# Top-k attention: where the unit outputs are normalised, and in what grouping they are turned back

## The chip, the cores and the metric

The kernel runs on the eight cores of one Trainium2 chip. Every core computes a part of the same network; cores do not wait for one another. The metric is the device time in microseconds of the slowest core. Each core has five engines that matter here, each working its own instructions in order: TensorE (PE; PEld is its weight load), VectorE (DVE), ScalarE (ACT), GpSimd (POOL) and SyncE (SP), which issues most DMAs. They are tied together by semaphores: an instruction may wait for a count and may add to one.

## The reference, cut to what matters

The network has four layers (L0 to L3), each with self or cross attention of 16 heads of 16 columns. The change lies in one of them, the top-k cross attention of layer L1:

```python
q = (h @ w_q + b_q).reshape(B, L, H, D)            # D = 16, H = 16, L = 1024
kv = (ctx @ w_kv + b_kv).reshape(B, Lc, 2, H, D)   # Lc = 154
scores = einsum('bqhd,bkhd->bhqk', q, k) / sqrt(D)
top_s, top_i = jax.lax.top_k(scores, 16)
attn = softmax(top_s)
o = einsum('bhqk,bhqkd->bqhd', attn, gathered v).reshape(B, L, C)
return o @ w_co + b_co
```

For every query and head the 16 largest of 154 scores are kept, turned into softmax weights, and applied to the values. The kernel gets this without a gather: it strikes the 16 largest scores out of a copy, takes exponentials of the scores and of the copy, and subtracts. The value matrices carry columns of ones, so the weighted sum delivers both the unnormalised output and the sum of weights. The division by that sum and the addition of the value bias come last. These last steps are what the change touches.

## The kernel before, in words

The program alternates token stages (projection, residual, norm, MLP, next projection) with attention stages. The top-k attention is the fourth of seven attention stages. Its work is cut into **8 units**: 4 groups of 4 heads, times 2 halves of the 1024 queries, in the order half 0 groups 0 to 3, half 1 groups 0 to 3. A unit has **8 tiles** k = 0 to 7; a tile is 128 queries and 2 heads, that is 128 x 308 scores. Two buffers exist of everything that belongs to a tile, so tile n+2 needs what tile n used.

The life of tile n:

- TensorE writes the scores (L1637). It waits until tile n-2's scores were read by ACT and DVE.
- VectorE strikes the 16 largest (L2016 to L2029): two MAX8 of the scores, two MATCH_REPLACE8 from the scores into a copy, two MAX8 and two MATCH_REPLACE8 on the copy. It waits for the scores (`max_full`) and, because the copy's buffer is used again, for `weight_ready` of tile n-2.
- GpSimd multiplies the two maxima by minus the scale (L1310, `negative_top`), which is the bias of both exponentials.
- ScalarE takes the exponentials of all scores (L1812, twice 128x154, `all_exponentials`) and, when the strike is over, of what is left (L1821, twice, `rest_exponentials`), which gives `weight_ready`.
- GpSimd subtracts the two (L1326, 128x308): these are the weights. In a loop turn k it first issues `negative_top` of the next tile, then possibly a piece of work for the next token stage (multiplying weights or biases by gates, L1249, L1254, L1261, or splitting queries, L645 to L651), then the subtraction.
- TensorE transposes the weights (L1654, L1655), ScalarE copies pairs of tiles out of PSUM (L1830, L1838), TensorE multiplies by the values (L1667, L1670, `pv`).

The life of a unit's output, p being the unit:

1. `raw(p)`: ScalarE copies the 128x512 output out of PSUM (L1712) at k = 4 of unit p+1.
2. `turn_raw(p)`: TensorE transposes it in four 128x128 pieces (L1589) into bank PS_MISC at k = 5. Queries now lie on partitions, and for each of 16 (query block, head) pairs there are 16 values and 16 copies of the sum.
3. `normalise(p)`: VectorE, after tile k = 7 of unit p+1, takes the reciprocal of 128x16 sums (L1877) and multiplies 128x256 values (L1879), both reading PSUM.
4. `turn_norm(p)`: TensorE transposes the result back in two pieces of 128x128 (L1597), at k = 0 of unit p+2.
5. `final(p)`: ScalarE adds the bias and writes `o_t` with two instructions of 64x256 (L1723), at k = 2 of unit p+2.

For the last units there is no later unit. After the last tile PE and ACT do `turn_norm(6)` and `final(6)` before the last `pv`, and `turn_raw(7)`, `normalise(7)`, `turn_norm(7)`, `final(7)` lie beside the next stage's projection (L736), whose first half needs the outputs of units 0 to 3 and whose second half needs all.

The order of the instructions of each engine is written out by hand in loops over p and k; no planner moves anything.

Of the kernel before, what the change touches and what calls it, by code (L numbers as in the profile page):

```python
# [282 lines left out]
def build_program(nc, ins, out):  # L283
# [3 lines left out]
    with ctx:  # L287
# [35 lines left out]
        minus_half = sb("minus_half", [P, 4])  # L323
        minus_scale = sb("minus_scale", [P, 2])

        WBYTES = (28 * 1024, 20 * 1024)
# [49 lines left out]

        sizes = [4 * HG * HD, 4 * HG, HG * 4 * 2, HG * 4 * 2, HG * 4 * 2, P // 2]
        o_norm, o_rsum, row_max, *neg_max, max_rows = carve(take(sum(sizes)), *sizes)
# [87 lines left out]
        scale_set = sem("scale_set")  # L466
        neg_top_ready = sem("neg_top_ready")
        max_link = sem("max_link")
# [823 lines left out]
        def s_ones(s):  # L1292
            return before(s, lambda a: a[0] != "topk")

        def pool_attention(pool, s):
            a = ATTENTION[s]
# [14 lines left out]

            pool.wait_ge(scale_set, 1)
# [195 lines left out]
        def last_outputs(pe, s):  # L1508

            p = halves(ATTENTION[s]) - 1  # L1510
            return lambda: turn_raw(pe, s, p, 0), lambda: turn_norm(pe, s, p)

# [65 lines left out]

        def turn_raw(pe, s, p, rows):

            a = ATTENTION[s]
            hb, rb = base(s, "half"), base(s, "maxrow")
            pe.wait_ge(raw_ready, hb + p + 1)
            if rows:
                pe.wait_ge(rows_ready, rb + p + rows)
            if p:
                pe.wait_ge(o_ready, hb + p)
            for t in range(a[3] // P):
                last = nc.tensor.transpose(ps[:, PS_MISC, t * P:(t + 1) * P], o_raw[:, t * P:(t + 1) * P], ident[:, :])  # L1589
            last.then_inc(raw_t_full, 1)  # L1590

        def turn_norm(pe, s, p):

            a = ATTENTION[s]
            pe.wait_ge(norm_ready, base(s, "half") + p + 1)
            for b in range(a[3] // (2 * P)):
                last = nc.tensor.transpose(ps[:, PS_MISC, b * P:(b + 1) * P], o_norm[:, 2 * b:2 * b + 2, :], ident[:, :])  # L1597
            last.then_inc(norm_t_full, 1)

# [20 lines left out]
        def pe_topk(pe, s):  # L1620
# [56 lines left out]
            for p in range(HV):  # L1677
                for k in range(8):
# [8 lines left out]
                    if k == 5 and p:  # L1687
                        turn_raw(pe, s, p - 1, 0)
# [12 lines left out]
        def act_o_copies(act, s):  # L1701
# [4 lines left out]
            def raw(p):  # L1706
# [5 lines left out]
                nc.scalar.activation(o_raw[:, 0:W], ps[:, PS_OUT, 0:W], ACT.Copy).then_inc(raw_ready, 1)  # L1712

            def final(p):
                u = unit(a, p)
                act.wait_ge(norm_t_full, hb + p + 1)
                c0 = first_query(a, p)
                for r in range(2):

                    rows = slice(64 * r, 64 * r + 64)  # L1720
                    dst = o_t[u % 2 * 64:u % 2 * 64 + 64, u // 2, c0:c0 + W].rearrange("p (b r t) -> p b r t", r=2, t=P)[:, :, r, :]
                    src = ps[rows, PS_MISC, 0:W // 2].rearrange("p (b t) -> p b t", t=P)
# [3 lines left out]
            return raw, final  # L1726

# [70 lines left out]

        def act_topk(act, s, raw, final):
            a = ATTENTION[s]  # L1800
# [40 lines left out]
            for p in range(HV):  # L1841
                for k in range(8):
# [25 lines left out]
        def dve_normalise(dve, s):  # L1868
# [3 lines left out]
            def normalise(p):  # L1872
                dve.wait_ge(raw_t_full, base(s, "topk") + p + 1)
                if p:
                    dve.wait_ge(norm_t_full, hb + p)
# [3 lines left out]
                nc.vector.tensor_tensor(o_norm[:, 0:T, :].rearrange("p t (j e) -> p (t j) e", j=HG), both[:, :, 0:HD],  # L1879
                                        o_rsum[:, 0:T * HG].unsqueeze(2).to_broadcast([P, T * HG, HD]), ALU.mult).then_inc(norm_ready, 1)  # L1880
# [116 lines left out]
        def dve_topk(dve, s, normalise):  # L1997
# [86 lines left out]
        def _(pool):  # L2084
            nc.gpsimd.memset(ones_row.bitcast(F32)[:, :], ONE_BF16_TWICE).then_inc(ones_row_ready, 1)
            nc.gpsimd.memset(ident[:, :], 0.0).then_inc(pool_link, 1)
            nc.gpsimd.memset(minus_half[:, :], -0.5).then_inc(pool_link, 1)
            nc.gpsimd.memset(minus_scale[:, :], -SCALE).then_inc(scale_set, 1)
            pool.wait_ge(pool_link, 2)
            nc.gpsimd.affine_select(out=ident[:, :], in_=ident[:, :], compare_op=ALU.not_equal, fill=1.0, base=0,  # L2090
# [254 lines left out]
def host_inputs(inputs):  # L2345
# [5 lines left out]
    for s, st in enumerate(TOKEN_STAGES):  # L2351
        if st["proj"]:
            w = a[st["proj"][0]]
            shared[st["proj"][0]] = on_partitions(w if ATTENTION[s - 1][0] == "topk" else of_blocks(w))
        if st["mlp"]:
# [15 lines left out]
    for (name, at), attention in zip(V_BIAS, ATTENTION):  # L2371
        if attention[0] == "topk":
            b = a[name][at:at + D].reshape(UNITS, 64).T
            v_bias.append(np.concatenate([b, b], axis=0))
        else:
            b = columns(of_blocks(a[name][at:at + D].reshape(D, 1)).reshape(-1))
            v_bias.append(np.concatenate([b, np.zeros_like(b)], axis=1))
    maps = []
# [33 lines left out]
```

## Time and profile before

| what | value |
| --- | --- |
| runs shown | 1009.53, 1026.64, 1016.76 us; median 1016.76 us |
| the profiled execution's own time | 1004.42 us |
| its span on the slowest core (core 3) | 1002.2 us |
| top-k stage, first to last strike on core 3 | from 520.7 us, 64 tiles |
| busy over the span | PE 84%, DVE 66%, ACT 49%, POOL 27% |
| busy from 640 to 660 us | DVE 19.59, ACT 17.51, PE 16.04, POOL 15.20 us of 20 |

The page gives shares over the whole span; the shares of the top-k stage are different, with DVE at 98% of a 20 us window. Times in the timeline are microseconds from the span's start. In the timeline a row "x2" merges two instructions of one kind, and its duration is from the first's start to the last's end. A bracket at a row's end tells how long the engine was idle before it and what ended that.

### The profile page before, as it was taken

Reading aid. Unit: us, or ns where it says so; the run is one execution under the profiler, and the core shown is the slowest. Engines: PE = TensorE matmul, PEld = TensorE weight load, DVE = VectorE, ACT = ScalarE, POOL = GpSimd, SP = SyncE. Lnnn points to the kernel's source line nnn. Section 1 sums busy time; section 2 is a strip of 40 time slices with the busy share of each in tenths; the row PEclk is TensorE's granted clock in tenths of the full one; section 3 lists DMA queues with packets and bytes.
Section 4 is the critical chain, followed back from the end, with each engine's and each line's share of the span. In section 5 each row is a group of like instructions: output and inputs, shape, how many; then the busy total and the mean of one; then the engine's idle time right before and its main releaser. Section 6 shows DMA issues by size and latency. Waiting matters only on the chain.

```text
span 1002.2 us, 15270 instructions; the slowest of 8 cores (991.8 to 1002.2 us)
## 1 busy us (share of the span) xinstructions
PE 837.0 (84%) x4936; PEld 418.7 (42%) x4936; DVE 665.3 (66%) x1872; ACT 488.5 (49%) x842; POOL 271.6 (27%) x389
## 2 busy tenths in 40 slices
PE   2899899899987889995778778789999889898577
PEld 1552222222242347654544444354646326333335
DVE  5998999899275862164879999954223787774341
ACT  1535566566832542163548888852112454257122
POOL 4511912600021430041126446733001122010130
PEclk9987999999996999996995676769999799799558
DMA  8457103000026400058132520000001521730210
GB/s 236 158 140 210 27 17 90 17 1 1 1 75 173 103 23 1 1 149 208 35 88 79 185 61 2 2 1 1 1 0 41 139 60 43 187 110 2 52 27 11
DMA packets 42228, 69.07 MB, mean 69 GB/s; under 512 B 10398, under 2 KB 30630, under 8 KB 41382
## 3 DMA queue, kind: packets, MB, share of 16 engines
q1 hardware_dynamic: 41326, 67.90, 24.9%
q8 instruction: 40, 0.66, 0.3%
q14 instruction: 38, 0.31, 0.1%
q10 hardware_dynamic: 824, 0.20, 0.1%
HBM read 51.54 MB, written 14.61 MB: 66 GB/s over the span
## 4 chain that ended last, share of the span: by engine, by line
PE 49%; DVE 23%; issue 11%; DMA 7%; ACT 4%; SPq 4%; POOL 2%; ACTq 0%; DVEq 0%; POOLq 0%
PE ps L760 9%; PE ps L736 7%; PE ps L1357 6%; PE ps L1427 5%; PE ps L1388 4%; DVE work L1934 4%; PE ps L1465 3%; PE ps L772 2%; DMA work<-work 2%; DVE work L1896 2%; DVE work L2016 2%; DVE work L1937 2%; PE ps L1436 2%; SPq L1124 2%; PE ps L1391 1%
## 5 line engine op out<-in xcount | busy, mean ns | idle before, releaser
L1775 ACT ACTIVATE work<-ps 128x1024 f32<-128x1024 f32 (+1 forms) x232 | 221.2, 982 | 165.5 <-PE ps L1388 57.5
L1934 DVE TENSOR_REDUCE work<-ps 128x1 f32<-128x512 f32 x320 | 204.4, 684 | 31.0 <-PE ps L1357 30.4
L660 POOL TENSOR_TENSOR work<-work,minus_half 128x2 f32<-128x2 f32 (+1 forms) x36 | 26.1, 725 | 379.2 <-DVE work L885 379.2
L1357 PE MATMUL ps<-work 96*128 96x512 bf16 x320 | 114.1, 416 | 7.7 <-DVE work L1934 5.7
L760 PE MATMUL ps<-work,weights 128*128 128x512 f32 (+1 forms) x224 | 92.6, 575 | 2.7 <-ACT work L801 2.7
L1937 DVE TENSOR_REDUCE work<-ps 128x2 f32<-128x308 f32 x144 | 59.5, 468 | 38.8 <-PE ps L1362 38.7
L911 DVE TENSOR_TENSOR x<-x,ps 128x512 f32<-128x512 f32 (+1 forms) x34 | 21.5, 633 | 95.0 <-PE ps L736 95.0
L772 PE MATMUL ps<-work,weights 128*128 128x512 f32 (+1 forms) x144 | 64.8, 601 | 10.7 <-ACT work L801 8.4
L1427 PE MATMUL ps<-work,v_ones 128*32 128x512 f32 x512 | 69.1, 611 | 3.9 <-DVE work L1896 3.5
L1388 PE MATMUL ps<-work 98*128 98x512 bf16 x256 | 70.0, 390 | 2.6 <-ACT work L1775 2.3
L1357 PEld LDWEIGHTS ps<-work 96*128 96x128 bf16 x320 | 27.9, 100 | 96.6 <-DVE work L1934 75.9
L651 POOL TENSOR_TENSOR work<-work 128x512 bf16<-128x512 f32 (+1 forms) x36 | 46.5, 1292 | 72.2 <-DVE work L873 72.2
L736 PE MATMUL ps<-weights,work 128*128 128x256 f32 x288 | 63.5, 381 | 2.5 <-ACTq L842 1.4
L760 PEld LDWEIGHTS ps<-work,weights 128*128 128x128 f32 x224 | 44.0, 197 | 49.0 <-issue 46.8
L1896 DVE STREAM_TRANSPOSE work<-ps 128x512 f32<-128x512 f32 (+1 forms) x40 | 26.3, 657 | 50.2 <-PE ps L1427 20.8
L736 PEld LDWEIGHTS ps<-weights,work 128*128 128x128 f32 x288 | 54.3, 190 | 12.2 <-ACTq L842 2.8
L1326 POOL TENSOR_TENSOR work<-work 128x308 f32<-128x308 f32 x64 | 53.5, 835 | 19.1 <-ACT work L1821 14.5
L801 ACT ACTIVATE work<-ps,mod 128x512 f32<-128x512 f32 (+1 forms) x30 | 21.3, 762 | 76.6 <-PE ps L700 64.6
L1362 PE MATMUL ps<-work 96*128 96x154 bf16 (+1 forms) x288 | 41.8, 268 | 14.9 <-DVE work L1937 5.5
L1637 PE MATMUL ps<-work 96*128 96x154 bf16 x128 | 24.3, 286 | 30.6 <-ACT work L1812 30.4
L1821 ACT ACTIVATE work<-work 128x154 f32<-128x154 f32 x128 | 46.6, 411 | 6.0 <-DVE work L2029 5.7
L1654 PE MATMUL ps<-ident,work 128*128 128x128 f32 x128 | 48.0, 384 | 1.7 <-POOL work L1326 1.5
(147 smaller groups left out, 1460.4 us busy)
## 6 DMA issues: line engine op xcount, KB each, us to landing
q_parts<-work SPq DMA_DIRECT2D x20, 384.0 KB, 2.8
work<-q_parts SPq DMA_DIRECT2D x37, 192.0 KB, 3.6
work<-q_parts SPq DMA_DIRECT2D x37, 128.0 KB, 3.4
k_parts<-work SPq DMA_DIRECT2D x12, 384.0 KB, 2.9
work<-k_parts SPq DMA_DIRECT2D x24, 192.0 KB, 3.6
work<-k_parts SPq DMA_DIRECT2D x24, 128.0 KB, 3.5
work<-q_parts SPq DMA_DIRECT2D x37, 64.0 KB, 3.3
weights<-in_L_xcond_w_ada SPq DMA_DIRECT2D x1, 2304.0 KB, 13.0
```

Source lines behind the costliest of these rows:

```text
L736: last = nc.tensor.matmul(ps[:, n % 4, at * D:(at + 1) * D], src, w[:, k, :], start=(k == 0), stop=(k == ks - 1))
L760: last = nc.tensor.matmul(ps[:, n % 4, 0:W], w[:, k, mm * P:(mm + 1) * P], xt[it["xt"] % 2][:, k, 0:W], start=(k == 0), stop=(k == KT - 1))
L772: last = nc.tensor.matmul(ps[:, n % 4, 0:wq], w[:, k, col:col + P], xt[it["xt"] % 2][:, k, 0:wq], start=(k == 0), stop=(k == KT - 1))
L1326: nc.gpsimd.tensor_tensor(tk_prob(k % 2), tk_exp(k % 2), tk_rest[k % 2], ALU.subtract).then_inc(prob_ready, 1)
L1357: last = nc.tensor.matmul(dst, qs[0:R_PAIRS, j, t * P:(t + 1) * P], k_cols(a, u, R_PAIRS, j, kh * CW, CW), start=True, stop=True)
L1388: last = nc.tensor.matmul(dst, k_cols(a, u, R_ALL, j, kt * P, P), qs[0:R_ALL, j, :], start=True, stop=True)
L1427: last = nc.tensor.matmul(out_bank[32 * j:32 * j + 32, :], v_ones[:, kt, u * HG + j, :], pr[:, j % 2 * CW:(j % 2 + 1) * CW], start=(kt == ...
L1654: nc.tensor.transpose(ps[:, PS_EXP + t % 2, j * P:(j + 1) * P], pr[:, 0:P], ident[:, :])
L1775: nc.scalar.activation(dst, src, ACT.Exp, scale=SCALE).then_inc(exp_done, 1)
L1821: last = nc.scalar.activation(tk_rest[b2][:, b, :], tk_left(b2)[:, b, :], ACT.Exp, bias=neg_top[b2][:, b:b + 1], scale=SCALE)
L1934: ins_ = nc.vector.tensor_reduce(rows_max[:, j, t, kh:kh + 1], src, AX.X, ALU.max)
L1937: ins_ = nc.vector.tensor_reduce(negs[:, jp * 2:jp * 2 + 2, t], src[:, 0:2 * S].rearrange("p (a s) -> p a s", a=2), AX.X, ALU.max, negate= ...
```

## The change

Four things change in the top-k stage:

- **Copy.** ScalarE gets a new 128x512 copy `turned_raw(p)` of the transposed output from PSUM to SBUF (GpSimd does not read PSUM in this program), at k = 6 of unit p+1, for units 0 to 6.
- **Normalising.** For units 0 to 6 GpSimd does it from that copy: `pow` of the 128x16 sums with exponent -1, then the 128x256 product. It stands behind the subtraction of tile k = 6 of unit p+1 and ahead of `negative_top` of the tile after next. VectorE keeps only unit 7.
- **Pairs.** The normalised output now has room for two units beside each other; `turn_norm` runs once for two units with four transposes, at k = 2 of units 3, 5, 7 and at the end, and `final` adds the bias with one 128x512 instruction for two units, at k = 3 and at the end. The column order of the values of a pair changes, so the host lays the projection's weights and the value biases out like those of the other stages.
- **End.** `turn_norm(6)` and `final(6)` ahead of the last products disappear, since unit 6 is turned back with unit 7.

```diff
@@ pool_attention
+            def normalise(p):
+                hb = base(s, "half")
+                pool.wait_ge(raw_copied, p + 1)
+                if p >= 2 and p % 2 == 0:
+                    pool.wait_ge(norm_t_full, hb + p)
+                heads = o_pair.rearrange("p (c e) -> p c e", e=2 * HD)
+                nc.gpsimd.tensor_tensor(o_rsum, heads[:, :, HD], minus_one[:, :], ALU.pow).then_inc(rsum_ready, 1)
+                pool.wait_ge(rsum_ready, hb + p + 1)
+                nc.gpsimd.tensor_tensor(normed_heads(p), heads[:, :, 0:HD], o_rsum.unsqueeze(2).to_broadcast([P, 4 * HG, HD]), ALU.mult)\
+                    .then_inc(norm_ready, 1)
...
                     nc.gpsimd.tensor_tensor(tk_prob(k % 2), tk_exp(k % 2), tk_rest[k % 2], ALU.subtract).then_inc(prob_ready, 1)
+                    if k == 6 and p:
+                        normalise(p - 1)
@@ turn_raw
             if p:
-                pe.wait_ge(o_ready, hb + p)
+                pe.wait_ge(raw_copied, p)
+                pe.wait_ge(o_ready, hb + p - p % 2)
@@ turn_norm
-            for b in range(a[3] // (2 * P)):
-                last = nc.tensor.transpose(ps[:, PS_MISC, b * P:(b + 1) * P], o_norm[:, 2 * b:2 * b + 2, :], ident[:, :])
-            last.then_inc(norm_t_full, 1)
+            for t in range(a[3] // P):
+                last = nc.tensor.transpose(ps[:, PS_MISC, t * P:(t + 1) * P], o_norm[:, t, :], ident[:, :])
+            last.then_inc(norm_t_full, 2)
@@ pe_topk
-                    if k == 0 and p >= 2:
+                    if k == 2 and p >= 3 and p % 2:
                         turn_norm(pe, s, p - 2)
             turn(HV - 1, 7)
-            turn_norm(pe, s, HV - 2)
             pv(HV - 1, 2)
@@ act_o_copies
+            def turned_raw(p):
+                act.wait_ge(raw_t_full, base(s, "topk") + p + 1)
+                if p:
+                    act.wait_ge(norm_ready, hb + p)
+                nc.scalar.activation(o_pair[:, 0:W], ps[:, PS_MISC, 0:W], ACT.Copy).then_inc(raw_copied, 1)
...
-                for r in range(2):
...
-                    last = nc.scalar.activation(dst, src, ACT.Identity, bias=v_bias[rows, vb, u:u + 1])
-                last.then_inc(o_ready, 1)
+                nc.scalar.activation(o_t[:, u // 2, c0:c0 + W], ps[:, PS_MISC, 0:W], ACT.Identity, bias=v_bias[:, vb, u // 2:u // 2 + 1])\
+                    .then_inc(o_ready, 2)
@@ act_topk
-                    if k == 2 and p >= 2:
+                    if k == 6 and p:
+                        turned_raw(p - 1)
+                    if k == 3 and p >= 3 and p % 2:
                         final(p - 2)
             rest_exponentials(HV - 1, 7)
-            final(HV - 2)
@@ dve_topk
                     strike(p, k)
-                    if k == 7 and p:
-                        normalise(p - 1)
             normalise(halves(a) - 1)
```

How GpSimd's instructions stand from tile k = 6 of a unit to the next `negative_top`, here in unit 5, where each tile also has a piece of gating. Before (L1310 is `negative_top`, L1254 the gating, L1326 the subtraction):

```order
L1310 TENSOR_TENSOR work<-work,minus_scale 128x2 [waits top_ready]
L1254 TENSOR_TENSOR weights<-weights,branch_gate 128x256 [waits lin_free3,w_loaded0,lin_free2,branch_loaded]
L1326 TENSOR_TENSOR work<-work 128x308 [waits weight_ready,turn_full]
L1310 TENSOR_TENSOR work<-work,minus_scale 128x2 [waits top_ready]
L1254 TENSOR_TENSOR weights<-weights,branch_gate 128x256 [waits lin_free3,w_loaded0,lin_free2,branch_loaded]
```

In the changed kernel (L1315 is `negative_top`, L1255 the gating, L1343 the subtraction, L1324 and L1326 the new pair):

```order
L1315 TENSOR_TENSOR work<-work,minus_scale 128x2 [waits top_ready]
L1255 TENSOR_TENSOR weights<-weights,branch_gate 128x256 [waits lin_free3,w_loaded0,lin_free2,branch_loaded]
L1343 TENSOR_TENSOR work<-work 128x308 [waits weight_ready,turn_full]
L1324 TENSOR_TENSOR work<-work,minus_one 128x16 [waits norm_t_full,raw_copied]
L1326 TENSOR_TENSOR work<-work 128x16x16 [waits rsum_ready]
L1315 TENSOR_TENSOR work<-work,minus_scale 128x2 [waits top_ready]
```

Two instructions have come between the subtraction of tile 6 and the `negative_top` of the next unit's tile 0; the subtraction of tile 7 stands behind both.

ScalarE at the end of the stage. Before (L1821 the rest exponentials, L1723 `final`, L1838 and L1830 the copies of turned weights, L1712 `raw`):

```order
L1821 ACTIVATE work<-work 128x154 [waits top_ready]
L1821 ACTIVATE work<-work 128x154
L1723 ACTIVATE o_t<-ps,small 64x2x128 [waits norm_t_full]
L1723 ACTIVATE o_t<-ps,small 64x2x128
L1838 ACTIVATE work<-ps 26x512 [waits pv_done,turn_full]
L1830 ACTIVATE work<-ps 128x512 [waits pv_done,turn_full]
L1838 ACTIVATE work<-ps 26x512 [waits pv_done,turn_full]
L1712 ACTIVATE work<-ps 128x512 [waits raw_t_full,pv_done]
```

In the changed kernel (L1838 the rest exponentials, L1855 and L1847 the copies, L1729 `raw`, L1740 `final`):

```order
L1838 ACTIVATE work<-work 128x154 [waits top_ready]
L1838 ACTIVATE work<-work 128x154
L1855 ACTIVATE work<-ps 26x512 [waits pv_done,turn_full]
L1847 ACTIVATE work<-ps 128x512 [waits pv_done,turn_full]
L1855 ACTIVATE work<-ps 26x512 [waits pv_done,turn_full]
L1729 ACTIVATE work<-ps 128x512 [waits raw_t_full,pv_done]
L1740 ACTIVATE o_t<-ps,small 128x512 [waits norm_t_full]
```

`final` of unit 6 no longer stands between the last exponentials and the copies for the last products.

## Rows read from the trace of the kernel before

**Rows 1.** Cores: span of the slowest core, and the mean granted TensorE clock.

```profile
core 3: 1002.2 us, clock 0.874
...
die 1 (median of its cores): 998.8 us, clock 0.871
```

**Rows 2.** Windows: length, then busy PE, PEld, DVE, ACT, POOL, clock, DMA.

```profile
600.00:620.00 20.00, 15.52 (x126) 8.81 (x124) 19.71 (x112) 17.73 (x50) 10.45 (x21) 0.66 0.01 2
...
640.00:660.00 20.00, 16.04 (x130) 9.33 (x129) 19.59 (x111) 17.51 (x50) 15.20 (x27) 0.67 0.01 2
```

**Rows 3.** Waits, 520 to 663 us: who waited for whom, total, times, longest.

```profile
POOL work L1310 <- DVE work L2017: 41.1, 55, 3.4
...
POOL work L1326 <- ACT work L1821: 14.5, 31, 1.1
...
DVE work L2016 <- PE ps L1637: 3.9, 1, 3.9
```

**Rows 4.** One line: VectorE's reciprocals, duration min/median/max in ns.

```profile
L1877 DVE RECIPROCAL work<-ps x8: 246/248/258, 555.0 to 671.4; 128x16 f32<-128x16 f32 x8
```

**Rows 5.** GpSimd's groups by form, whole span: count, busy us, mean ns.

```profile
L660 POOL TENSOR_TENSOR work<-work,minus_half 128x2 f32<-128x2 f32 x32 | 23.6, 739 | 322.0 <-DVE work L885 322.0
L1254 POOL TENSOR_TENSOR weights<-weights,branch_gate 128x256 f32<-128x256 f32 x32 | 22.8, 733 | 7.2 <-DMA weights<-in_L_xcond_w_qkv 7.2
L1310 POOL TENSOR_TENSOR work<-work,minus_scale 128x2 f32<-128x2 f32 x64 | 12.2, 191 | 42.0 <-DVE work L2017 41.1 <-ACT work L1821 0.6
...
L660 POOL TENSOR_TENSOR work<-work,minus_half 128x1 f32<-128x1 f32 x4 | 2.5, 615 | 57.1 <-DVE work L885 57.1
...
L1282 POOL TENSOR_TENSOR weights<-weights 128x16 f32<-128x16 f32 x2 | 0.4, 217 | 0.2
```

**Rows 6.** Timeline across a unit's end: start, duration, engine, line.

```profile
605.50 0.67 ACT L1812 ACTIVATE work<-ps,work 128x154 f32<-128x154 f32 x2 [0.18 <-DVE work L2021]
605.65 1.06 PE L1589 MATMUL ps<-ident,work 128*128 128x128 f32 x4
...
606.47 0.74 ACT L1821 ACTIVATE work<-work 128x154 f32<-128x154 f32 x2 [0.29 <-DVE work L2029]
...
607.35 0.84 POOL L1326 TENSOR_TENSOR work<-work 128x308 f32<-128x308 f32 x1 [0.19 <-ACT work L1821]
...
608.45 0.25 DVE L1877 RECIPROCAL work<-ps 128x16 f32<-128x16 f32 x1
...
609.07 0.32 DVE L2016 MAX8 work<-ps 128x8 f32<-128x154 f32 x1
...
609.70 0.19 POOL L1310 TENSOR_TENSOR work<-work,minus_scale 128x2 f32<-128x2 f32 x1 [1.51 <-DVE work L2017]
...
610.33 0.67 ACT L1812 ACTIVATE work<-ps,work 128x154 f32<-128x154 f32 x2 [0.49 <-DVE work L2021]
...
611.17 0.32 DVE L2016 MAX8 work<-ps 128x8 f32<-128x154 f32 x1
...
611.29 0.74 ACT L1821 ACTIVATE work<-work 128x154 f32<-128x154 f32 x2 [0.29 <-DVE work L2029]
...
613.28 0.32 DVE L2016 MAX8 work<-ps 128x8 f32<-128x154 f32 x1
```

**Rows 7.** Timeline of the stage's end.

```profile
661.74 0.74 ACT L1821 ACTIVATE work<-work 128x154 f32<-128x154 f32 x2
...
662.62 0.83 POOL L1326 TENSOR_TENSOR work<-work 128x308 f32<-128x308 f32 x1 [1.58 <-PE ps L1655]
...
664.00 0.38 PE L1597 MATMUL ps<-ident,work 128*128 128x128 f32 x2
664.42 0.95 ACT L1723 ACTIVATE o_t<-ps,small 64x256 f32<-64x256 f32 x2 [1.94 <-PE ps L1597]
665.40 0.59 ACT L1838 ACTIVATE work<-ps 26x512 f32<-26x512 f32 x1
665.89 0.57 ACT L1830 ACTIVATE work<-ps 128x512 f32<-128x512 f32 x1
```

More of the change, by code:

```diff
@@ L324, in build_program @@
         minus_scale = sb("minus_scale", [P, 2])
+        minus_one = sb("minus_one", [P, 4 * HG])
         WBYTES = (28 * 1024, 20 * 1024)
@@ L375, in build_program @@
         xrest = carve(take(2 * CW), CW, CW)
[L377 removed]
+        sizes = [4 * 2 * HG * HD, 4 * HG, HG * 4 * 2, HG * 4 * 2, HG * 4 * 2, P // 2]
         o_norm, o_rsum, row_max, *neg_max, max_rows = carve(take(sum(sizes)), *sizes)
@@ L466, in build_program @@
         scale_set = sem("scale_set")
-        neg_top_ready = sem("neg_top_ready")
+        neg_top_ready, raw_copied = sem("neg_top_ready"), sem("raw_copied")
         max_link = sem("max_link")
@@ L1293, in s_ones, with normed_heads @@
             return before(s, lambda a: a[0] != "topk")
+        def normed_heads(p):
+            return o_norm.rearrange("p t (j r e) -> p (t j) r e", j=HG, r=2)[:, :, p % 2, :]
         def pool_attention(pool, s):
@@ L1510, in last_outputs @@
             p = halves(ATTENTION[s]) - 1
-            return lambda: turn_raw(pe, s, p, 0), lambda: turn_norm(pe, s, p)
+            return lambda: turn_raw(pe, s, p), lambda: turn_norm(pe, s, p)
         def token_banks_free(pe, s):
@@ L1577, in pe_short, with turn_raw @@
             return ()
-        def turn_raw(pe, s, p, rows):
+        def turn_raw(pe, s, p):
             a = ATTENTION[s]
-            hb, rb = base(s, "half"), base(s, "maxrow")
+            hb = base(s, "half")
             pe.wait_ge(raw_ready, hb + p + 1)
-            if rows:
-                pe.wait_ge(rows_ready, rb + p + rows)
             if p:
-                pe.wait_ge(o_ready, hb + p)
+                pe.wait_ge(raw_copied, p)
+                pe.wait_ge(o_ready, hb + p - p % 2)
             for t in range(a[3] // P):
@@ L1687, in pe_topk @@
                     if k == 5 and p:
-                        turn_raw(pe, s, p - 1, 0)
+                        turn_raw(pe, s, p - 1)
                     if k % 2 == 0 and k >= 4:
@@ L1712, in raw @@
                 nc.scalar.activation(o_raw[:, 0:W], ps[:, PS_OUT, 0:W], ACT.Copy).then_inc(raw_ready, 1)
+            def turned_raw(p):
[3 more added lines that the diff above has]
+                nc.scalar.activation(o_pair[:, 0:W], ps[:, PS_MISC, 0:W], ACT.Copy).then_inc(raw_copied, 1)
             def final(p):
-                u = unit(a, p)
+                u, c0 = unit(a, p), first_query(a, p)
                 act.wait_ge(norm_t_full, hb + p + 1)
-                c0 = first_query(a, p)
-                for r in range(2):
-                    rows = slice(64 * r, 64 * r + 64)
-                    dst = o_t[u % 2 * 64:u % 2 * 64 + 64, u // 2, c0:c0 + W].rearrange("p (b r t) -> p b r t", r=2, t=P)[:, :, r, :]
-                    src = ps[rows, PS_MISC, 0:W // 2].rearrange("p (b t) -> p b t", t=P)
-                    last = nc.scalar.activation(dst, src, ACT.Identity, bias=v_bias[rows, vb, u:u + 1])
-                last.then_inc(o_ready, 1)
-            return raw, final
+                nc.scalar.activation(o_t[:, u // 2, c0:c0 + W], ps[:, PS_MISC, 0:W], ACT.Identity, bias=v_bias[:, vb, u // 2:u // 2 + 1])\
+                    .then_inc(o_ready, 2)
+            return raw, turned_raw, final
         def act_add_bias(act, s):
@@ L1797, in act_attention, with act_topk @@
             final(HV - 1)
-        def act_topk(act, s, raw, final):
+        def act_topk(act, s, raw, turned_raw, final):
             a = ATTENTION[s]
@@ L1873, in normalise @@
                 dve.wait_ge(raw_t_full, base(s, "topk") + p + 1)
-                if p:
-                    dve.wait_ge(norm_t_full, hb + p)
+                dve.wait_ge(norm_t_full, hb + p - 1)
                 both = ps[:, PS_MISC, 0:T * P].rearrange("p (c e) -> p c e", e=2 * HD)
@@ L2088, in _ @@
             nc.gpsimd.memset(minus_scale[:, :], -SCALE).then_inc(scale_set, 1)
+            nc.gpsimd.memset(minus_one[:, :], -1.0).then_inc(scale_set, 1)
             pool.wait_ge(pool_link, 2)
@@ L2353, in host_inputs @@
             w = a[st["proj"][0]]
-            shared[st["proj"][0]] = on_partitions(w if ATTENTION[s - 1][0] == "topk" else of_blocks(w))
+            shared[st["proj"][0]] = on_partitions(of_blocks(w))
         if st["mlp"]:
@@ L2371, in host_inputs @@
     for (name, at), attention in zip(V_BIAS, ATTENTION):
[L2372 to L2377, printed above, removed]
+        b = columns(of_blocks(a[name][at:at + D].reshape(D, 1)).reshape(-1))
+        v_bias.append(np.concatenate([b, np.zeros_like(b)], axis=1))
     maps = []
```

4 lines of the change are left out of this document (2 added, 2 removed).

## The prediction

> **What bounds the kernel now.** I read the cores first: core 3 is the slowest, 1002.2 us of span in an execution of 1004.42 us, and the median core of the other die lies 3.4 us below [rows 1], so no die is disturbed and core 3 can be read for all. Then the windows of the top-k stage: VectorE is busy 19.6 to 19.7 of 20 us, ScalarE 17.5 to 17.7, TensorE 15.5 to 16.0 at a granted clock of 0.66 (a mix of 1.2 and 2.4 GHz stretches), GpSimd 10 to 15 [rows 2]. The waits say the same: VectorE lost 3.9 us once, at the start; GpSimd waits 41 us for VectorE's maxima and 14.5 us for ScalarE [rows 3]. So VectorE sets the stage, one tile per 2.10 us (609.07 to 611.17) [rows 6], and the others have slack, GpSimd most on average. What matters is not that average but the slack in the place where the new work is put. The end of the stage is another matter: there the strikes are over and the chain goes through ScalarE, GpSimd and TensorE [rows 7].
>
> **VectorE's gain.** Normalising starts at 608.45 and the next strike at 609.07: 0.62 us [rows 6], of which the reciprocal is 0.25 [rows 4]. There are eight of these; the eighth stays on VectorE, and the seventh came after the last strike. Six lie ahead of it: 6 x 0.62 = **3.7 us gained**, if the strikes keep their pace.
>
> **What GpSimd's two instructions cost.** The product of 128x256 is priced by the gating product of the same size, 0.73 us [rows 5]; its stride and broadcast may add a little. The `pow` of 128x16 is the unknown. The trace has pow of one column at 0.615 us and of two columns at 0.739, while a product of two columns takes 0.191 and an add of sixteen 0.217 [rows 5]. So pow has a cost per column of some 0.124 us, and 0.615 + 15 x 0.124 = 2.5 us. Bounds: from below 0.74, if more columns cost no more than in other operations; from above 16 columns at 0.37 each (half of the two-column row) = 5.9 us. I take 2.5, since the difference of the two rows is the only thing that shows what a further column of this operation costs. The Trainium skill (GPSIMD Engine Reference, section 3.1) gives elementwise work of two inputs about 2.6 cycles per element at 1.2 GHz, which for 14 more columns adds 0.03 us to 0.74, an estimate; by it the sum below would be negative.
>
> **Where they stand.** With `pow` 2.5, product 0.73 and about 0.1 for each hand-over, GpSimd is taken for 3.4 us. The place is one of the worst: before, after the subtraction of tile 6 (607.35 to 608.19) it idled 1.51 us until `negative_top` of the next unit's tile 0 [rows 6]. Queued behind the new pair are that `negative_top` and tile 7's subtraction. ScalarE's exponentials wait for the first, and its rest exponentials stand behind those; the strike two tiles on waits for these (`weight_ready`), and for scores that wait for the exponentials.
>
> Worked out on [rows 6], unit boundary at 608.45 without VectorE's normalising:
> - TensorE's raw transposes end at 605.65 + 1.06 = 606.71. ScalarE's new copy (priced by its copy of the same size, 0.57 [rows 7]) runs to about 607.3, so tile 6's rest exponentials move from 606.47 to 607.3, and the subtraction from 607.35 to about 608.1. It ends at 608.95.
> - pow 609.05 to 611.55, product to 612.4, `negative_top` to 612.65.
> - exponentials of tile 0 from 612.75, rest exponentials behind them 0.6 later, done about 614.05.
> - The strike of tile 2 would start at 608.45 + 2 x 2.10 = 612.65 and starts at 614.15: **1.5 us late**.
>
> Where the clock is at its upper level the transposes end earlier and the copy delays nothing: 0.9. In two of the units (5 and 6) a gating piece of 0.73 stands ahead of tile 6's subtraction: up to 0.7 more. Mean 1.3; six boundaries count for VectorE: 6 x 1.3 = **7.8 us lost**. A stall starts once pow is over about 1.0 us (1.6 without the late copy), and the gain is eaten at about 1.6.
>
> **Copy and final on ScalarE.** Per two units: 2 x 0.57 for the new copies, 0.57 for one 128x512 bias in place of 2 x 0.95 [rows 7]: 1.71 against 1.90, nothing on balance. What hides it is the 2.3 us that ScalarE idles per 20 [rows 2]; without it each copy would cost its 0.57.
>
> **Turning pairs.** TensorE's four transposes take 1.06 us at the lower clock [rows 6] where two took half; the number over two units is the same, but they now come together at k = 2, which already has scores, turned weights and `pv`, and `final` waits for them at k = 3, ahead of tile 3's rest exponentials. At the lower clock that makes the turn some 0.5 to 1 us too long; at the upper clock nothing. Bounds 0 and 1.06 + 0.57 = 1.6; three places (units 3, 5, 7), 0.7 each: **2 us lost**.
>
> **The end.** Before, ScalarE ended its rest exponentials at 662.48, idled 1.94 us for `turn_norm(6)`, did `final(6)` to 665.37, and only then the copies for the last products [rows 7]. Without it the copy of the last turned tile could start once that tile is turned, at about 664.15 instead of 665.89: 1.7 us gained. But GpSimd's seventh `pow` and product now stand ahead of the last subtraction, which starts at 662.62 with GpSimd having idled 1.58 us [rows 7]: 3.4 - 1.6 = 1.8 later, plus up to 0.4 by the copy. Together **+0.3**. After that `turn_norm(7)` is two transposes longer and `final(7)` 0.38 shorter: zero.
>
> **Sum:** -3.7 + 7.8 + 2 + 0.3 = **+6.4 us**, 0.6%. Against the profiled execution's 1004.42 that is 1010.8. That execution is faster than all runs shown, whose median is 1016.76 with one run 1.7% above the lowest; the mean of the two lower ones is 1013.1. I put the sum on that: **1020 us**.
>
> **The rivals.**
> - *pow is cheap per column* (0.75 us): GpSimd's block is 1.7 us, 1.5 of it idle before; no strike waits for it. -3.7 + 2 at the turned pairs, and at the end -1.7 + 0.5: -2.9, so 1010. For it: the fixed part of pow is most of the two rows, and an add grows by only some 2 ns per column. Against it: two rows of one operation that differ by 0.124 us for one column. This is how it would go by the rule in the Trainium skill (GPSIMD Engine Reference, section 3.1).
> - *Worse than forecast, past 2%:* pow at 5.9 us. Each of the six stalls grows by 3.4 and so does the end: 6.4 + 24 = +30, so 1043. It decides from about 4.5 us of pow on (6.4 + 7 x 2 = 20). For it: the exponent and values are others than in the trace's rows, and the columns lie 32 elements apart. Against: nothing in the rows grows that fast.
> - *TensorE becomes the bound.* Its work per unit barely changes and VectorE's goes from 17.4 to 16.8; at the lower clock TensorE's 16 of 20 us would stretch close to that. Then the gain of 3.7 is lost, with 2 us more at the pairs, whatever pow costs: +2 to +5, 1017. Against it: the clock rises when TensorE is pressed, as its mean of 0.66 rather than 0.5 shows [rows 2].
> - *The change doesn't act*, since something else holds the strikes: 1013. VectorE's 98% [rows 2] speaks against that.
>
> **How the numbers follow.** Chances: forecast 0.57, cheap pow 0.20, TensorE 0.10, dear pow 0.08, no effect 0.05. Forecast's own range: mean stall 0.8 to 1.9, pairs 0 to 4.9: about 0 to +13, 1013 to 1026. The range of the whole has to take in cheap pow and the scatter of the runs shown (1009.5 to 1016.8 without the highest), and leaves dear pow out: **1006 to 1034**. A measurement of this kernel can tell about 2% from no change, 20 us. Slower by more than that takes dear pow: 0.08. Faster by more has no mechanism, since all that could be gained is 3.7 + 1.7 = 5.4 us: 0.02 for scatter. Within 2%: 0.90.
>
> **What the changed profile would show.** VectorE: no reciprocal but one, and gaps of 1 to 2 us before the strike of tile 2 (and now and then 3) of each unit, with ScalarE's rest exponentials or TensorE's scores as releaser. GpSimd: seven pow of 128x16 near 2.5 us; near 0.8 the first rival holds, near 6 the second. Strikes of tiles 4 or 5 in units 3, 5, 7 late by under 1 us. At the end no idle ScalarE before a `final`, but a last subtraction 2 us later after the last strike. The forecast is wrong if pow is not linear in the columns, or if ScalarE catches up what a late `negative_top` costs.

## The result: 1.7% slower, and what the profile after shows

The changed kernel took 1031.44 us in the median of five runs (1025.49 to 1033.91), the kernel before 1016.76 us in five. The ratio of the runs in which no die was slowed down is 1.0172, 95% interval 1.0115 to 1.0228: slower without doubt, but whether by more than 2% is open. The forecast was 1020 us with a range of 1006 to 1034: the direction and the chain at the unit boundaries were right, the sizes of several terms were not. The sum gave +6.4 us; the ratio stands for +17, the two medians lie 14.7 apart.

What the stage costs can be read far more sharply than the whole. On each core I take two distances from the timeline: **strikes**, from the first MAX8 of tile 0 to the end of the last strike, and **end**, from there to the end of the last raw copy. Before, the eight cores agree on 140.8 to 140.9 us and 7.6 to 8.2. After, they show 155.0 to 156.5 and 9.4. With means of 140.85 and 7.83 against 155.70 and 9.38 that is 14.9 + 1.5 = 16.4 us, nearly all of the 17. So the rest of the program is not where the time went.

Cores of the changed kernel, span and mean granted TensorE clock. The rows answer to [rows 1]:

```profile
core 3: 1009.0 us, clock 0.868
core 4: 1024.9 us, clock 0.851
```

Core 4 is the slowest, but its strikes took 155.0 us, less than core 3's 156.1; its surplus lies behind the stage: 350.8 us from there to its end against 336.5 on core 3, at a granted clock of 0.82 against 0.90 from 690 to 1009 us. I read core 3, as before.

Windows of core 3 (length, busy PE, PEld, DVE, ACT, POOL, clock, DMA), against [rows 2]:

```profile
600.00:620.00 20.00, 15.49 (x122) 8.15 (x120) 18.34 (x105) 15.91 (x46) 12.74 (x22) 0.67 0.00 1
...
640.00:660.00 20.00, 15.19 (x120) 7.81 (x119) 17.61 (x98) 15.39 (x45) 17.49 (x27) 0.67 0.01 2
```

VectorE has fallen from 19.6 to 17.6 busy us of 20 (640 to 660), although it was relieved of work: it waits. No engine is full. GpSimd rose to 17.5 in the second window and is not full either.

Waits of core 3 in the stage (who waited for whom, total, times, longest), against [rows 3]:

```profile
POOL work L1315 <- DVE work L2034: 21.8, 32, 3.4
DVE work L2033 <- ACT work L1838: 17.4, 17, 1.9
ACT work L1829 <- POOL work L1315: 16.2, 8, 2.6
```

Two rows are new. VectorE's strikes wait 17.4 us for ScalarE's rest exponentials, and ScalarE's exponentials wait 16.2 us for GpSimd's `negative_top`. GpSimd's own waiting for VectorE's maxima halved, from 41.1 to 21.8: that was the slack. The new instructions on GpSimd (duration min/median/max in ns):

```profile
L1324 POOL TENSOR_TENSOR work<-work,minus_one x7: 2898/2907/2912, 550.8 to 673.1; 128x16 f32<-128x16 f32 x7
L1326 POOL TENSOR_TENSOR work<-work x7: 618/619/620, 553.8 to 676.1; 128x256 f32<-128x256 f32 x7
```

`pow` takes 2.91 us instead of the 2.5 forecast, the product 0.62 instead of 0.73. One unit boundary of core 3, in the order of time; it answers to [rows 6]:

```profile
609.53 0.84 POOL L1343 TENSOR_TENSOR work<-work 128x308 f32<-128x308 f32 x1 [0.64 <-ACT work L1838]
...
610.19 0.31 DVE L2033 MAX8 work<-ps 128x8 f32<-128x154 f32 x1
610.33 2.91 POOL L1324 TENSOR_TENSOR work<-work,minus_one 128x16 f32<-128x16 f32 x1
...
613.31 0.62 POOL L1326 TENSOR_TENSOR work<-work 128x256 f32<-128x256 f32 x1
...
613.89 0.19 POOL L1315 TENSOR_TENSOR work<-work,minus_scale 128x2 f32<-128x2 f32 x1
...
614.11 0.67 ACT L1829 ACTIVATE work<-ps,work 128x154 f32<-128x154 f32 x2 [2.54 <-POOL work L1315]
614.67 0.73 ACT L1838 ACTIVATE work<-work 128x154 f32<-128x154 f32 x2
...
615.65 0.33 DVE L2033 MAX8 work<-ps 128x8 f32<-128x154 f32 x1 [1.19 <-ACT work L1838]
...
618.18 0.33 DVE L2033 MAX8 work<-ps 128x8 f32<-128x154 f32 x1 [0.33 <-ACT work L1838]
```

Tile 0 starts at 610.19. Its `negative_top`, which in [rows 6] ended 0.8 after the strike's start, ends at 614.08, 3.1 late; the exponentials, the rest exponentials and then tile 2's strike follow in a chain, each released by the one ahead. The strike of tile 2, due two pitches of 2.10 after 610.19, at 614.39, starts at 615.65. This is one of the cheap boundaries: TensorE's transposes of the weights took 0.27 to 0.33 us each from 608.2 to 611.1 and the granted clock read 1.00 from 611 to 614 us, its upper level (2.4 GHz). Then TensorE had nothing to do for 3.84 us, and its next transposes took 0.42 us. And there is a second loss one strike later, 0.33 us at 618.18: ScalarE has not caught up.

The stage's end on core 3, against [rows 7]:

```profile
673.10 2.91 POOL L1324 TENSOR_TENSOR work<-work,minus_one 128x16 f32<-128x16 f32 x1
...
676.67 0.83 POOL L1343 TENSOR_TENSOR work<-work 128x308 f32<-128x308 f32 x1
677.55 0.48 PE L1672 MATMUL ps<-ident,work 128*128 128x128 f32 x1 [3.70 <-POOL work L1343]
...
677.82 0.42 PE L1673 MATMUL ps<-ident,work 128*26 128x128 f32 x1
...
678.71 0.60 ACT L1847 ACTIVATE work<-ps 128x512 f32<-128x512 f32 x1 [4.42 <-PE ps L1673]
```

Nobody waits for `final(6)` any more, but the last subtraction could have started at 673.8, when the rest exponentials ended (673.09 + 0.74), and starts at 676.67; TensorE idles 3.70 us, and then transposes at 0.42 us a piece. The kernel before took 0.27 in the same place:

```profile
663.67 0.27 PE L1655 MATMUL ps<-ident,work 128*26 128x128 f32 x1
```

### The profile page after: what moved, and what is told of

It is laid out like the page before. It is cut to its first block, busy times and chain, and to the rows that moved or that the text cites. A ratio compares the mean times of both kernels' runs of the same rounds, so it can differ in the third digit from the quotient of the medians.

```text
span 1024.9 us, 15273 instructions; the slowest of 8 cores (1007.7 to 1024.9 us)
## 1 busy us (share of the span) xinstructions
PE 857.0 (84%) x4936; PEld 426.6 (42%) x4936; DVE 663.5 (65%) x1858; ACT 485.7 (47%) x837; POOL 296.4 (29%) x404
## 4 chain that ended last, share of the span: by engine, by line
PE 55%; DVE 17%; issue 7%; DMA 6%; POOL 5%; ACT 5%; SPq 4%; ACTq 0%; POOLq 0%; DVEq 0%
PE ps L761 9%; PE ps L737 8%; PE ps L1376 6%; PE ps L1446 5%; DVE work L1951 4%; PE ps L1407 4%; PE ps L1484 3%; PE ps L773 3%; POOL work L1324 2%; PE ps L1455 2%; DVE work L1913 2%; DVE work L1954 2%; SPq L1125 2%; PE ps L1672 2%; SPq L1091 2%
## 5 line engine op out<-in xcount | busy, mean ns | idle before, releaser
L1376 PE MATMUL ps<-work 96*128 96x512 bf16 x320 | 116.4, 423 | 5.5 <-DVE work L1951 4.7
L761 PE MATMUL ps<-work,weights 128*128 128x512 f32 (+1 forms) x224 | 92.7, 575 | 2.7 <-ACT work L802 2.7
L773 PE MATMUL ps<-work,weights 128*128 128x512 f32 (+1 forms) x144 | 68.1, 627 | 9.6 <-ACT work L802 7.3
L1343 POOL TENSOR_TENSOR work<-work 128x308 f32<-128x308 f32 x64 | 53.6, 837 | 32.7 <-ACT work L1838 30.9
L1829 ACT ACTIVATE work<-ps,work 128x154 f32<-128x154 f32 x128 | 41.9, 377 | 23.4 <-POOL work L1315 15.9
```

The source lines that it names most:

```text
L761: last = nc.tensor.matmul(ps[:, n % 4, 0:W], w[:, k, mm * P:(mm + 1) * P], xt[it["xt"] % 2][:, k, 0:W], start=(k == 0), stop=(k == KT - 1))
L773: last = nc.tensor.matmul(ps[:, n % 4, 0:wq], w[:, k, col:col + P], xt[it["xt"] % 2][:, k, 0:wq], start=(k == 0), stop=(k == KT - 1))
L1376: last = nc.tensor.matmul(dst, qs[0:R_PAIRS, j, t * P:(t + 1) * P], k_cols(a, u, R_PAIRS, j, kh * CW, CW), start=True, stop=True)
```

## Experiments

The first eight kernels ran with one profile each, beside a run of the kernel before (1006.41 us); after_early and the two timed ones ran together later, beside 23 runs of it (median 1017.61). The two distances, smallest and largest of the eight cores, in us:

| kernel | strikes | end |
| --- | --- | --- |
| before | 140.8 to 140.9 | 7.6 to 8.2 |
| the change | 155.0 to 156.5 | 9.4 |
| no_pow | 141.0 to 142.0 | 6.2 to 6.7 |
| two_pow | 170.9 to 173.9 | 12.4 |
| split_pow | 142.2 to 142.8 | 5.6 to 6.2 |
| pairs_only | 145.7 to 145.8 | 5.2 to 5.8 |
| pairs_early | 141.0 to 141.1 | 5.2 to 6.1 |
| after_early | 150.5 to 152.4 | 8.3 to 9.4 |
| end_only | 140.9 | 5.2 to 6.6 |
| recip_best | 138.1 to 138.5 | 5.6 to 6.6 |

**What does pow cost the stage?** The same instruction stream with a product in its place; the outputs of seven units are then not divided by their sums:

```diff
-  nc.gpsimd.tensor_tensor(o_rsum, heads[:, :, HD], minus_one[:, :], ALU.pow).then_inc(rsum_ready, 1)
+  nc.gpsimd.tensor_tensor(o_rsum, heads[:, :, HD], minus_one[:, :], ALU.mult).then_inc(rsum_ready, 1)
```

> The changed kernel with the pow of 128x16 replaced by a product of the same size on GpSimd (the outputs of seven units are then not divided by the sum). Measure: first strike to end of last strike on a core, 140.8 to 140.9 us before and 155.0 to 156.5 in the changed kernel. Theory A (the pow of 2.9 us holds negative_top back and each unit boundary loses 1.7 to 2.9 us, 13.3 in all; turning pairs costs another 7.0, in units 3, 5 and 7): GpSimd's block falls from 3.5 to 0.9 us, boundary stalls vanish, the pair stalls stay: 142 to 144 us. From the end of the last strike to the end of the last raw copy 9.4 falls to 6 to 6.5. Rival B (the new copy on ScalarE, waiting for TensorE's raw transposes, makes the boundary stall, whatever pow costs): 150 us or more. Rival C (pair stalls are only a consequence of the late products): 138 to 139 us.

Measured: 141.5 us in the mean, just below the 142 to 144 of theory A, and far from B and C. `pow` alone accounts for 14.2 of the 14.9 us by which the strikes grew; that is more than the boundary stalls, since the pair stalls shrank as well. The copy on ScalarE is innocent: rival B falls. What VectorE still waited for in this kernel (core 3):

```profile
DVE work L2033 <- ACT work L1838: 4.4, 5, 1.4
```

4.4 us instead of 17.4, at the pairs and up to three strikes behind them. So the 3.7 us gained on VectorE are lost again there, even without `pow`.

**Is it one for one?** A second pow ahead of the product:

```diff
+  nc.gpsimd.tensor_tensor(o_rsum, heads[:, :, HD], minus_one[:, :], ALU.pow).then_inc(extra_pow, 1)
+  pool.wait_ge(extra_pow, p + 1)
   nc.gpsimd.tensor_tensor(o_rsum, heads[:, :, HD], minus_one[:, :], ALU.pow).then_inc(rsum_ready, 1)
```

> The changed kernel with the pow of 128x16 done twice in a row for each unit (the second overwrites the first with the same). First strike to last strike's end was 155.0 to 156.5 us. Theory A (beyond the slack GpSimd's block is on the path of every unit boundary, one for one): 7 more pows of 2.9 us, six of which lie ahead of a strike: 155.8 + 6 x 2.9 = 173 us, and the end (last strike to end of last raw copy) 9.4 + 2.9 = 12.3. Rival E (the stall is bounded by ScalarE's or TensorE's queue and catches up within the unit): 160 us or less.

Measured: 172.9 us in the mean, and 12.4 at the end. Both numbers are theory A's, and rival E falls. ScalarE's wait for `negative_top` doubled from 16.2 us (core 3):

```profile
ACT work L1832 <- POOL work L1316: 33.4, 7, 5.6
```

Once the block is longer than the slack, every further microsecond of it is a microsecond of the stage, at six boundaries and at the end.

**Is it GpSimd's load or the length of the block?** Four pows of 4 columns, spread over four tiles, which is more work than one of 16; the product stands by itself behind tile 2, so the pairs are turned at k = 3 and biased at k = 4 (not shown):

```diff
-                    if k == 6 and p:
-                        normalise(p - 1)
+                    if k >= 6 and p:
+                        pow_piece(p - 1, k - 6)
+                    if k < 2 and p >= 2:
+                        pow_piece(p - 2, k + 2)
+                    if k == 2 and p >= 2:
+                        normalise(p - 2)
...
```

> The changed kernel with the pow of 16 columns as four of 4 columns (1.02 us each by the widths measured, 4.1 in all), one behind the subtraction of each of the tiles 6, 7, 0 and 1, the product behind that of tile 2; four transposes at k = 3 and final at k = 4. GpSimd is busy 1.2 us longer per unit than in the changed kernel. Theory A (the length of the one block against the slack of 1.9 us decides, not GpSimd's sum): the boundary stalls fall from 13.3 to 3 us or less; 139 to 145 us from first strike to last strike's end. Rival F (GpSimd's added busy time decides): 155.8 + 7 = 163 us or at least no less than 155. The end: two pieces of 1.02 and no product ahead of the last subtraction, 9.4 - 1.5 = 7.9 or less.

Measured: 142.6 us, end 5.9 in the mean. Rival F falls: GpSimd does 1.2 us more per unit and the strikes take 13 us less. The edit also moves the pairs, but the gaps tell the two apart: before the strikes of tiles 2 to 4 of units 2 to 7, where the changed kernel lost 13.3 us, this one lost 2.0 (means of eight cores). Some 11 us are therefore the splitting's; moving the pairs alone left the gaps before tiles 2 and 3 nearly as they were (after_early, below). VectorE's waits for the rest exponentials in this kernel (core 3):

```profile
DVE work L2046 <- ACT work L1850: 3.8, 8, 0.9
```

The gaps lie mostly in units 5 to 7, where from tile 3 of unit 5 on each tile also has a piece of 0.73 us for the next token stage, and beside it even a `pow` of 1.0 us seems not to fit; leaving those pieces out was not tried. Its strikes still take 1.7 us longer than before; only its end is shorter.

**What does pow cost by width?** Instructions behind GpSimd's last one, otherwise the kernel before. `pw_in` holds 3.0 everywhere, `pw_exp` -1:

```diff
+            for w in (1, 2, 4, 8, 16):
+                nc.gpsimd.tensor_tensor(pw_out[:, at:at + w], pw_in[:, at:at + w], pw_exp[:, 0:w], ALU.pow).then_inc(pw_link, 1)
+                at += w
+            nc.gpsimd.tensor_tensor(pw_out[:, 32:48], pw_in.rearrange("p (a b) -> p a b", b=8)[:, :, 0], pw_exp[:, :], ALU.pow).then_inc(pw_link, 1)
+            nc.gpsimd.tensor_tensor(pw_out[:, 48:64], pw_in[:, 0:16], pw_in[:, 16:32], ALU.pow).then_inc(pw_link, 1)
+            nc.gpsimd.tensor_tensor(pw_out[:, 64:80], pw_in[:, 0:16], pw_exp[:, :], ALU.mult).then_inc(pw_link, 1)
```

> The kernel before, with additional instructions on GpSimd after its last one: pow of 1, 2, 4, 8 and 16 columns beside each other with exponent -1, of 16 columns that lie 8 apart, of 16 with the value 3.0 as exponent, and a product of 16 columns. Linear theory (a fixed part and a part per column): 0.6, 0.75, 1.05, 1.7 and 2.9 us, 0.155 per column. Rival (the exponent -1 or the stride made it dearer than the 2.5 forecast from exponent -0.5): 16 columns beside each other stay at or below 2.5, and 8 apart or another exponent differ by 0.3 or more. Product of 16: 0.2.

GpSimd's groups by form (count, busy us, mean ns; core 6, and no core differs by more than 6 ns):

```profile
L2117 POOL TENSOR_TENSOR pw_out<-pw_in,pw_exp 128x16 f32<-128x16 f32 x1 | 2.9, 2907 | 0.0
L2118 POOL TENSOR_TENSOR pw_out<-pw_in 128x16 f32<-128x16 f32 x1 | 2.9, 2900 | 0.0
L2115 POOL TENSOR_TENSOR pw_out<-pw_in,pw_exp 128x16 f32<-128x16 f32 x1 | 2.9, 2895 | 0.0
...
L2115 POOL TENSOR_TENSOR pw_out<-pw_in,pw_exp 128x8 f32<-128x8 f32 x1 | 1.6, 1635 | 0.0
...
L2115 POOL TENSOR_TENSOR pw_out<-pw_in,pw_exp 128x4 f32<-128x4 f32 x1 | 1.0, 1017 | 0.0
...
L2115 POOL TENSOR_TENSOR pw_out<-pw_in,pw_exp 128x2 f32<-128x2 f32 x1 | 0.7, 699 | 0.0
L2115 POOL TENSOR_TENSOR pw_out<-pw_in,pw_exp 128x1 f32<-128x1 f32 x1 | 0.6, 550 | 0.1
L2119 POOL TENSOR_TENSOR pw_out<-pw_in,pw_exp 128x16 f32<-128x16 f32 x1 | 0.2, 219 | 0.0
```

A straight line: (2895 - 550) / 15 = 156 ns per column on a fixed part of 0.39 us. Neither the other stride (L2117) nor the other exponent (L2118) changed it. A product of the same size took 0.219 us, a thirteenth of `pow`. The Trainium skill (GPSIMD Engine Reference, section 3.1) gives about 2.6 cycles per element at 1.2 GHz, measured there on an addition. Products agree with it: from 16 columns to the 256 of the plain gating product, 0.219 to 0.733 us, it is 2.1 ns per column, or 2.6 such cycles. `pow`, at 156 ns per column, does not.

**What do the pairs cost by themselves?** Normalising back on VectorE and in PSUM, no copy on ScalarE, pairs as in the change (the semaphore waits that go with it are not shown):

```diff
@@ pool_attention
-                    if k == 6 and p:
-                        normalise(p - 1)
@@ act_topk
-                    if k == 6 and p:
-                        turned_raw(p - 1)
@@ dve_topk
+                    if k == 7 and p:
+                        normalise(p - 1)
...
```

> The changed kernel with normalising back on VectorE for all units, at its old place and from PSUM, without ScalarE's copy; outputs still turned back and biased in pairs, at k = 2 and k = 3 of units 3, 5, 7 and at the end. First strike to last strike end: Theory A (four transposes at k = 2 and final at k = 3 overload TensorE's turn): 140.9 plus up to 7.0, at least 144 us, with gaps before the strikes of tile 5 in units 3, 5, 7. Rival C (pairs cost nothing by themselves): 140.9. The end, last strike to end of last raw copy: 7.6 to 8.2 before; with final(6) gone and no pow ahead of the last subtraction 5.9 to 6.5.

> As pairs_only, with the four transposes at k = 1, where TensorE has no product with the values, and final at k = 2. Theory A (it is the coincidence of the transposes with a product with the values at k = 2, and of final with tile 3, that costs): 140.9 to 142 us from first strike to last strike's end, and the gaps of pairs_only gone or halved. Rival D (any four transposes in a row cost it at the lower clock, wherever they stand): the same as pairs_only, 144 us or more.

The second moves two calls:

```diff
-                    if k == 2 and p >= 3 and p % 2:
+                    if k == 1 and p >= 3 and p % 2:
                         turn_norm(pe, s, p - 2)
-                    if k == 3 and p >= 3 and p % 2:
+                    if k == 2 and p >= 3 and p % 2:
                         final(p - 2)
```

Measured: 145.8 us in the mean, then 141.0. Turned at k = 2 the pairs cost 4.9 us in three places; at k = 1 they cost 0.2. Rivals C and D fall. How it comes about, pairs_only, core 3, unit 3 (L1613 the pair's transposes, L1738 `final`, L1836 the rest exponentials, L2030 a strike's start):

```profile
580.85 0.32 DVE L2030 MAX8 work<-ps 128x8 f32<-128x154 f32 x1
...
581.28 1.11 PE L1613 MATMUL ps<-ident,work 128*128 128x128 f32 x4
...
582.49 0.69 ACT L1738 ACTIVATE o_t<-ps,small 128x512 f32<-128x512 f32 x1 [1.33 <-PE ps L1613]
...
583.08 0.57 ACT L1853 ACTIVATE work<-ps 26x512 f32<-26x512 f32 x1
...
583.55 0.72 ACT L1836 ACTIVATE work<-work 128x154 f32<-128x154 f32 x2
...
584.53 0.33 DVE L2030 MAX8 work<-ps 128x8 f32<-128x154 f32 x1 [1.50 <-ACT work L1836]
```

What counts is ScalarE's queue: it stands 1.33 us before `final` until the four transposes are done, and the rest exponentials that the strike needs are queued behind.

Does the same move help the changed kernel?

> The changed kernel with nothing moved but the four transposes of a pair, from k = 2 to k = 1, and final, from k = 3 to k = 2. Theory A: GpSimd's block is as before, so the boundary gaps stay near 3.5 to 3.9 us; the gaps before the strikes of tile 5 in units 3, 5, 7 (3.9 to 4.1 us, 5.7 us over the pitch of 2.10 in all) fall to 2.1 to 2.4: 155.7 - 5 = 150 to 152 us. Rival G (at k = 1 the transposes wait for the product that GpSimd ends late, and TensorE is held): no gain, 154 us or more.

Measured: 151.7 us in the mean, 4.0 less than the change. The distances between the strikes at the boundaries stayed at 3.3 to 3.8 us. Those before tile 5 in units 3, 5, 7 fell from between 3.9 and 4.1 to between 2.1 and 2.5, as expected, but before tile 4 there is now one of 2.9. Rival G falls too: the product had ended 4.4 us or more before the transposes began, on every core. It is `final` again, one tile ahead (core 3, unit 3):

```profile
594.53 1.06 PE L1615 MATMUL ps<-ident,work 128*128 128x128 f32 x4
...
595.69 0.69 ACT L1740 ACTIVATE o_t<-ps,small 128x512 f32<-128x512 f32 x1 [1.06 <-PE ps L1615]
...
596.28 0.72 ACT L1838 ACTIVATE work<-work 128x154 f32<-128x154 f32 x2
...
597.26 0.33 DVE L2033 MAX8 work<-ps 128x8 f32<-128x154 f32 x1 [0.72 <-ACT work L1838]
```

**What is the end worth?** The kernel before with two calls moved:

```diff
             turn(HV - 1, 7)
-            turn_norm(pe, s, HV - 2)
             pv(HV - 1, 2)
+            turn_norm(pe, s, HV - 2)
             pv(HV - 1, 3)
@@ act_topk
-            final(HV - 2)
             rest_copy(HV - 1, 2)
             turned_copy(HV - 1, 3)
             rest_copy(HV - 1, 3)
+            final(HV - 2)
```

> The kernel before with one move: turning back unit 6 stands between the last two products with the values instead of ahead of both, and its final behind the last copies instead of ahead of them. The strikes stay at 140.8 to 140.9 us. Theory: from the last strike's end to the end of the last raw copy 7.6 to 8.2 before falls by 1.7 us (1.94 idle and 0.95 of final, less the wait for the last turned tile), to about 6.0. Rival: the chain runs through GpSimd's last subtraction and TensorE alone, and nothing is gained: 7.5 or more.

Measured: 5.85 us in the mean instead of 7.83, close to the 6.0 expected. So `final(6)` did stand in the way.

**Can the good parts be had?** The reciprocal on VectorE from PSUM, only the product on GpSimd, the pairs turned early as in pairs_early (not shown). VectorE's `normalise` ends behind the reciprocal for all units but the last:

```diff
@@ pool_attention, normalise
-                nc.gpsimd.tensor_tensor(o_rsum, heads[:, :, HD], minus_one[:, :], ALU.pow).then_inc(rsum_ready, 1)
...
-                    if k == 6 and p:
+                    if k == 7 and p:
                         normalise(p - 1)
@@ dve_topk
+                    if k == 7 and p:
+                        normalise(p - 1)
...
```

> VectorE takes the reciprocal of seven units from PSUM (0.25 us) behind tile 7, GpSimd only the product (0.62 us in the changed kernel) behind tile 7's subtraction, from ScalarE's copy; four transposes at k = 1, final at k = 2. Theory A (a block of 0.6 us fits in GpSimd's slack of 1.9): no boundary stalls; six times 0.62 - 0.3 = 1.9 us gained: 139 us from first to last strike's end, end 5.5 to 6.5. Rival B (ScalarE's new copy costs by itself): 141 us or more.

Measured: 138.1 to 138.5 us, below the 139 expected, end 6.1 in the mean: 2.6 + 1.7 = 4.3 us less than before. On core 3 no row of the stage's waits has VectorE waiting for ScalarE. The copy, which rival B blamed, is in this kernel.

> The same kernel as recip_best, timed against the kernel before in five rounds. One look gave 138.1 to 138.5 us for the strikes against 140.8 to 140.9 and 5.6 to 6.6 against 7.6 to 8.2 at the end, 4.3 us less together: a ratio of 0.9957, within what a few rounds can hardly tell from 1.

> The same kernel as end_only, timed in five rounds: 2.0 us less at the end of the stage, a ratio of 0.998; an interval that holds 1 is expected.

Against the kernel before: recip_best 0.9963 (0.9924 to 1.0002), end_only 0.9941 (0.9902 to 0.9980). Both differ from it by less than 2%. end_only is the only one whose interval leaves out 1, though its profile shows a saving of 2 us, 0.2%, and recip_best's 4.3; the two intervals overlap for the most part, and which is faster isn't settled by them. By the two distances in the trace it is recip_best.

## Why the prediction missed

The signs of all terms were right, and so was the chain at the boundary (pow, late `negative_top`, late rest exponentials, late strike). Two terms of the sum failed: the boundaries, priced at 7.8 us, cost 13.3, since the sum stopped at the first late strike and took too low a `pow`; and the pairs, priced at 2, cost 6.4. The sizes, from the mean gaps over eight cores:

- **VectorE's gain, -3.7:** as forecast. Besides, of 2.6 us of short gaps in VectorE's own stream (below) only 1.4 still stand by themselves; the rest fall into waits or into gaps counted below: -1.2, a term that the sum did not have.
- **The price of pow, 2.5:** it is 2.91. The step from one to two columns was read from two rows of means [rows 5]; 615 and 739 each average pairs of durations about 0.1 apart, and the difference of 0.124 was trusted to 0.001 over 15 columns. The line itself was right, its slope is 0.156. Six boundaries: 2.4 us of the miss.
- **The boundary, 1.3 each, 7.8 in all:** measured 13.3, of which 0.6 are VectorE's own short gaps (no_pow has them in the same two places). The strike of tile 2 came 1.58 us late in the mean, 1.48 without those; less 0.4 for the dearer `pow` and plus 0.1 for the cheaper product that is 1.2, so this step held. What was left out of the sum is the strike of tile 3, named there as late "now and then": it came another 0.42 us late in every unit, 0.94 in the two with gating, and that of tile 4 a little, 3.9 us in all. The working stopped at the first late strike, though ScalarE had two tiles' work to catch up.
- **The pairs, 0.7 each, 2 in all:** the step that failed most for its size. Measured 1.8, 1.9 and 2.0 before the strikes of tile 5, and another 0.3 each before the first strike of units 4 and 6: 6.4. The prediction named the wait of `final` but priced only by how much TensorE's turn is too long; what counted was `final` holding ScalarE's queue until all four transposes were done. Its own upper bound of 1.6 was exceeded; in no_pow the same places cost 1.2 to 1.5, in pairs_only 1.6 to 1.9.
- **The end, +0.3:** measured +1.5. Taking out `final(6)` was worth 2.0 to 2.4, more than the 1.7 forecast; but pow and product held the last subtraction for 2.8 us, and after 3.7 us without work TensorE did the last transposes at 0.42 us a piece instead of 0.27.

Together 13.3 + 6.4 - 3.7 - 1.2 + 1.5 = 16.3 of the 16.4 us measured. That the measured 1031 us still lies in the stated range is no merit of the sum: the range was made wide for the scatter of the runs. And the sum was put on a base of 1013.1 us, not on the median before of 1016.76, so that the forecast stood only 3.2 us above that median, where 14.7 were measured.

Of the rivals, cheap pow is refuted by its row, 2.91 us; dear pow at 5.9 is too, although two_pow shows that its step was right, one us of stall for each further us of `pow`. "TensorE becomes the bound" doesn't hold either: its busy time fell from 16.0 to 15.2 of 20 (640 to 660 us). What the rivals lacked is the case that happened: the forecast's own mechanism, with each of its waits a bit longer.

## What to carry to other kernels

An engine that idles a quarter to half of the time can still be the worst place for new work, if its queue feeds the engine that bounds: compare the longest single block with the slack of the next instruction queued behind it (here about 2 us, an estimate: a block of 3.56 us made the strike 1.58 us late), not the sum with the idle time. One 2.9 us instruction per unit cost the stage 14 us in all; four pieces of 1.0 in its place, more work in all, took some 11 of them away. And when a wait is late, follow it for at least as many tiles as there are buffers, since the engine in between must catch up; and look whether an in-order queue has put a harmless instruction, waiting for something slow, in front of the urgent one.

## What the runs showed of the hardware

- GpSimd's pow costs 156 ns per column of 128 partitions on 0.39 us, over five widths (pow_widths), the same on all eight cores and with the one other stride and the one other exponent tried; a product of 16 columns takes 219 ns.
- GpSimd's product of 128x256 with one input broadcast along 16 columns and the other operand and the output in every second block of 16 took 0.619 us, the plain one 0.733 [rows 5]. Which of the layouts makes it faster was not tried.
- VectorE, when it never waits, takes 0.23 to 0.35 us longer for about every sixth strike (some 13 us apart), at the same strikes on all eight cores of a kernel; the first two, ahead of tiles 7 and 13, are the same in all kernels. The profile puts most of these gaps down to issue, some to VectorE's own instruction before. Nine of them lie in the stage before, 2.6 us; their cause stays open.
- VectorE's pitch stayed at 2.09 us while GpSimd's pow ran beside it (strikes at 610.19 and 612.28, pow from 610.33 to 613.24): here the two did not hinder each other.
